# Gated two-layer graph network on one core: half of the first expert up-projection as three rounded products, one logits product and one constant moved

### Which function is being tuned?

```python
# x: (256, 512); e = 16 experts, h = 64
raw_gates = softmax(layernorm(x) @ w_gating)                   # logits: (256, 16)
gate_1, gate_2, dispatch, combine = top2_gating(raw_gates)     # with a capacity for each expert
hidden = relu(einsum('ebcd,edh->ebch', expert_inputs, w1))     # up-projection, 512 -> 16 * 64
expert_outputs = einsum('ebch,ehd->ebcd', hidden, w2)          # down-projection
output = einsum('ebcd,bnec->bnd', expert_outputs, combine)
x = x + output
xn = layernorm(x)                                              # second layer begins
```

### What was edited?

Blocks 4 to 7 of the first up-projection become three rounded products for each chunk. ScalarE copies the high part of the right half of `up0` (four copies of 128x512) ahead of its copies to `yT`, and the high part of `xT` after the exponential of the gates; GpSimd subtracts the low parts: eight of 128x256 for the weights, from when the second normalised tile stands, and eight of 128x128 for `xT`. Block 0 moves ahead of the second tile's logits, block 4 ahead of the positions. `pick` is made after the gates, with a semaphore of its own apart from that of `spread`; it is first read in the second layer.

```diff
--- before.py
+++ after.py
@@ -251,6 +251,7 @@
         hx_biased = sem("hx_biased")
 
         xT_high, xT_low = sem("xT_high"), sem("xT_low")
+        up0_high, up0_low, spread_ready = sem("up0_high"), sem("up0_low"), sem("spread_ready")
         up1_high, up1_low = sem("up1_high"), sem("up1_low")
 
         dve_step, pool_step = sem("dve_step"), sem("pool_step")
@@ -354,16 +355,42 @@
                 pool.wait_ge(mix_scaled, t + 1)
                 nc.gpsimd.tensor_tensor(mixed[:, t, :], mixed[:, t, :], x_rows[:, t, :], ALU.add).then_inc(mix_ready, 1)
             roots(2)
+
+            def xT_low_part(t, i, n):
+                cols = slice(t * P, (t + 1) * P)
+                pool.wait_ge(xT_ready[t], i + 1)
+                pool.wait_ge(xT_high, n)
+                for c in range(C):
+                    ins = nc.gpsimd.tensor_tensor(xT_lo[:, c, cols], xT[:, c, cols], xT_hi[:, c, cols].bitcast(f32),
+                                                  ALU.subtract)
+                ins.then_inc(xT_low, 1)
+
+            w = Weight("up0")
+            pool.wait_ge(xn_ready, 2 * T)
+            for c in range(C):
+                pool.wait_ge(up0_high, c + 1)
+                for o in range(0, D, N):
+                    cols = slice(D + o, D + o + N)
+                    nc.gpsimd.tensor_tensor(w.low(c)[:, cols], w.at(c, D + o, D + o + N),
+                                            high[2 * c + 1][:, o:o + N].bitcast(f32), ALU.subtract).then_inc(up0_low, 1)
+            for t in range(T):
+                xT_low_part(t, 1, t + 1)
             pool.wait_ge(masks_ready, 1)
             then(nc.gpsimd.memset(spread[:, :, :, :].bitcast(f32), 0.0))
-            for p in (0, LOW):
-                fill(spread[p:p + EXPERTS[0], :, :, :], 0, [[-2, 8], [-1, 2], [0, FF]], 1)
+            fill(spread[0:EXPERTS[0], :, :, :], 0, [[-2, 8], [-1, 2], [0, FF]], 1)
+            low = spread[LOW:LOW + EXPERTS[0], :, :, :]
+            nc.gpsimd.affine_select(out=low, in_=low.bitcast(f32), compare_op=ALU.not_equal,
+                                    fill=1.0, base=0, pattern=[[-2, 8], [-1, 2], [0, FF]], channel_multiplier=1)\
+                .then_inc(spread_ready, 1)
+            pool.wait_ge(spread_ready, 1)
+            pool.wait_ge(gate_ready, 1)
             then(nc.gpsimd.memset(pick[:, :, :].bitcast(f32), 0.0))
             fill(pick[0:2 * H, :, :], 0, [[-1, 2 * H], [0, P]], 1)
             low = pick[LOW:LOW + 2 * H, :, :]
             nc.gpsimd.affine_select(out=low, in_=low.bitcast(f32), compare_op=ALU.not_equal,
                                     fill=1.0, base=0, pattern=[[-1, 2 * H], [0, P]], channel_multiplier=1)\
                 .then_inc(selectors_ready, 1)
+            pool.wait_ge(selectors_ready, 1)
             roots(3)
             pool.wait_ge(xT_full, 6)
             nc.gpsimd.tensor_scalar(xn[:, :, :], xn[:, :, :], -1.0, None, ALU.add).then_inc(xn_less_one, 1)
@@ -394,7 +421,7 @@
                 cols = slice(t * P, (t + 1) * P)
                 pool.wait_ge(xn_ready, 4 * T + T)
                 pool.wait_ge(xT_ready[t], 5)
-                pool.wait_ge(xT_high, T + t + 1)
+                pool.wait_ge(xT_high, 2 * T + t + 1)
                 for c in range(C):
                     ins = nc.gpsimd.tensor_tensor(xT_lo[:, c, cols], xT[:, c, cols], xT_hi[:, c, cols].bitcast(f32),
                                                   ALU.subtract)
@@ -497,6 +524,10 @@
                 act.wait_ge(qT_full, j + 1)
                 copy(qT[:, 2 * j:2 * j + 2, :], bank[4 + j][:, :].rearrange("p (c n) -> p c n", c=2))\
                     .then_inc(qT_ready, 1)
+            w = Weight("up0")
+            for c in range(C):
+                act.wait_ge(*arrived(w.unit(c)))
+                copy(high[2 * c + 1], w.at(c, D)).then_inc(up0_high, 1)
             yT_part(0, (4, 5))
             walk_high()
             copy(count[:, :, :], bank[3][:, :].rearrange("p (c n) -> p c n", c=T)).then_inc(count_ready, 1)
@@ -516,6 +547,13 @@
                 copy(high[slot], w.at(c)).then_inc(w_high, 1)
 
             gate_exp(prob[:, :, :], lg[:, :, :], 0)
+
+            def xT_high_part(t, i):
+                act.wait_ge(xT_ready[t], i + 1)
+                copy(xT_hi[:, :, t * P:(t + 1) * P], xT[:, :, t * P:(t + 1) * P]).then_inc(xT_high, 1)
+
+            for t in range(T):
+                xT_high_part(t, 1)
             for m in range(8):
                 if m == 6:
                     gateT_part(0, 6)
@@ -557,13 +595,9 @@
             xT_part(2, 4)
 
 
-            def xT_high_part(t, i=2):
-                act.wait_ge(xT_ready[t], i + 1)
-                copy(xT_hi[:, :, t * P:(t + 1) * P], xT[:, :, t * P:(t + 1) * P]).then_inc(xT_high, 1)
-
-            xT_high_part(0)
+            xT_high_part(0, 2)
             hx_part(0)
-            xT_high_part(1)
+            xT_high_part(1, 2)
             act.wait_ge(wa_full, 2)
             copy(wa[:, 1:C:2, 2 * H:A2], bank[7][:, 0:C * A2].rearrange("p (c n) -> p c n", c=C)[:, 1:C:2, 2 * H:A2])\
                 .then_inc(wa_ready, 1)
@@ -1080,7 +1114,7 @@
             def xT_low_part(t):
                 cols = slice(t * P, (t + 1) * P)
                 dve.wait_ge(xT_ready[t], 3)
-                dve.wait_ge(xT_high, t + 1)
+                dve.wait_ge(xT_high, T + t + 1)
                 V.tensor_tensor(xT_lo[:, :, cols], xT[:, :, cols], xT_hi[:, :, cols].bitcast(f32), ALU.subtract)\
                     .then_inc(xT_low, 1)
 
@@ -1443,7 +1477,7 @@
             def up_split(m, part=range(C)):
                 w, cols = Weight("up1"), slice(m * P, (m + 1) * P)
                 dst = half(m // 2, m % 2)
-                pe.wait_ge(xT_low, 2 * T)
+                pe.wait_ge(xT_low, 3 * T)
                 for c in part:
                     pe.wait_ge(up1_low, (C - 1) * (c + 1))
                     mm(dst, high[c][:, cols], xT_hi[:, c, :], start=c == 0, stop=False)
@@ -1451,6 +1485,19 @@
                     ins = mm(dst, w.low(c)[:, cols], xT_hi[:, c, :], start=False, stop=c == C - 1)
                 if m % 2 and C - 1 in part:
                     ins.then_inc(up_full, 1)
+
+            def up0_split(m0, m1):
+                w = Weight("up0")
+                pe.wait_ge(xT_low, T)
+                for m in range(m0, m1):
+                    dst, o = half(m // 2, m % 2), (m - C) * P
+                    for c in range(C):
+                        pe.wait_ge(up0_low, 2 * c + 2)
+                        mm(dst, high[2 * c + 1][:, o:o + P], xT_hi[:, c, :], start=c == 0, stop=False)
+                        mm(dst, high[2 * c + 1][:, o:o + P], xT_lo[:, c, :], start=False, stop=False)
+                        ins = mm(dst, w.low(c)[:, D + o:D + o + P], xT_hi[:, c, :], start=False, stop=c == C - 1)
+                    if m % 2:
+                        ins.then_inc(up_full, 1)
 
             def down(name, t, dst, k, L, opened, part=None):
                 w = Weight(name)
@@ -1468,7 +1515,7 @@
             def rows_split(name, dst, t, chunks=range(C)):
                 w, (slot, low_ready, count) = Weight(name), SPLIT[name]
                 cols = slice(t * P, (t + 1) * P)
-                pe.wait_ge(xT_low, t + 1)
+                pe.wait_ge(xT_low, T + t + 1)
                 for c in chunks:
                     pe.wait_ge(low_ready, count + c + 1)
                     mm(dst, xT_hi[:, c, cols], high[slot + c], start=c == 0, stop=False)
@@ -1591,16 +1638,19 @@
                 ins = nc.tensor.transpose(bank[6][:, kc * A2:kc * A2 + 2 * H], waT[:, kc * P:(kc + 1) * P],
                                           ident[0:2 * H, 0:2 * H])
             ins.then_inc(wa_full, 1)
+            pe.wait_ge(sum_made, 2)
+            pe.wait_ge(xT_ready[1], 2)
+            up("up0", 0, 1)
             logits(7, 0, 1, (1,))
-            pe.wait_ge(sum_made, 2)
-            up("up0", 0, 4)
+            up("up0", 1, 4)
+            up0_split(4, 5)
             positions(0, 7)
-            up("up0", 4, 6)
+            up0_split(5, 6)
             gate_rows(0, 6)
-            up("up0", 6, 7)
-            pe.wait_ge(selectors_ready, 1)
+            up0_split(6, 7)
+            pe.wait_ge(spread_ready, 1)
             gate_spread(0, (4, 5, 7, 6))
-            up("up0", 7, 8)
+            up0_split(7, 8)
             down("down0", 0, bank[0][:, :], 8, 0, False)
             down("down0", 1, bank[1][:, :], 8, 0, False, range(0, 5))
             xT_made(2, xn, (4, 1), (0,))
@@ -1635,6 +1685,7 @@
 
             pe.wait_ge(alT_ready, 1)
             pe.wait_ge(wa_ready, 2)
+            pe.wait_ge(selectors_ready, 1)
             for j in range(2):
                 broadcast(PAIR[j], 2 * j, alT, src_full)
             rows_split("q1", bank[5][:, :], 0, (2, 3)).then_inc(q_full, 1)
```

### What did one profiled run look like?

The page is one execution under the profiler, slowest core; times in us unless marked ns, Lnnn a source line. Parts: engine busy times, 40 slices in busy tenths (PEclk is TensorE's granted clock), DMA queues, the critical chain, the costliest instruction groups (busy, mean ns, idle before and its releaser), DMA issues.

```text
span 197.9 us, 2765 instructions
## 1 busy us (share of the span) xinstructions
PE 190.8 (96%) x907; PEld 128.8 (65%) x907; DVE 141.1 (71%) x428; ACT 70.8 (36%) x166; POOL 47.9 (24%) x72
## 2 busy tenths in 40 slices
PE   6999999999999999999999999999998999999993
PEld 4787464775653599864466667789883455498840
DVE  2899889999868561179653797999973688966212
ACT  3456564521421211145013049981246303124400
POOL 5400020000034109800117029000110694134000
PEclk9999999999999999999999999999999999999999
DMA  6999899993506230029000000000008300000002
GB/s 186 363 381 346 247 298 384 420 408 148 198 0 214 89 126 0 0 64 328 32 0 3 0 2 0 3 0 0 0 7 286 136 0 0 0 5 0 0 2 106
DMA packets 8958, 23.65 MB, mean 120 GB/s; under 512 B 2408, under 2 KB 2408, under 8 KB 8944
## 3 DMA queue, kind: packets, MB, share of 16 engines
q1 hardware_dynamic: 8656, 23.42, 33.2%
q10 hardware_dynamic: 288, 0.07, 0.2%
HBM read 22.95 MB, written 0.52 MB: 119 GB/s over the span
## 4 chain that ended last, share of the span: by engine, by line
PE 89%; DVE 7%; issue 1%; POOL 1%; ACT 1%; POOLq 0%; DVEq 0%
PE bank L1320 15%; PE bank L1346 10%; PE bank L1438 8%; PE bank L1462 8%; PE bank L1357 7%; PE bank L1395 7%; PE bank L1505 5%; PE bank L1520 4%; PE bank L1401 3%; PE bank L1474 3%; PE bank L1334 2%; PE bank L1476 2%; PE bank L1475 2%; PE bank L1584 2%; PE bank L1386 2%; DVE raw_r L756 1%
## 5 line engine op out<-in xcount | busy, mean ns | idle before, releaser
L1346 PE MATMUL bank<-raw,xT 128*128 128x512 f32 x56 | 25.0, 594 | 0.0
L1462 PE MATMUL bank<-raw,ring 128*128 128x512 f32 x48 | 21.3, 592 | 0.0
L334 POOL TENSOR_TENSOR rstd<-veps,minus_half 128x1 f32<-128x1 f32 x12 | 7.9, 660 | 50.5 <-DVE veps L666 47.9
L921 DVE TENSOR_SCALAR ring<-iota_bf,edges,radix 128x128 bf16<-128x128 bf16 x64 | 17.5, 312 | 0.1
L1346 PEld LDWEIGHTS bank<-raw,xT 128*128 128x128 f32 x56 | 10.2, 190 | 11.2 <-issue 11.0
L1438 PE MATMUL bank<-xT,raw 128*128 128x256 f32 x72 | 16.7, 384 | 0.0
L1462 PEld LDWEIGHTS bank<-raw,ring 128*128 128x128 f32 x48 | 9.0, 190 | 9.7 <-issue 9.6
L1357 PE MATMUL bank<-xT,raw 128*128 128x256 f32 x64 | 15.1, 386 | 0.2 <-issue 0.2
L1395 PE MATMUL bank<-raw,yT 128*128 128x512 f32 x32 | 14.5, 594 | 0.0
L1438 PEld LDWEIGHTS bank<-xT,raw 128*128 128x128 f32 x72 | 13.3, 190 | 1.7
L478 ACT ACTIVATE ring<-iota_bf,turn 128x256 bf16<-128x256 bf16 x32 | 13.2, 499 | 2.7 <-PE bank L1520 2.7
(11 more groups left out here) (300 smaller groups left out, 399.5 us busy)
## 6 DMA issues: line engine op xcount, KB each, us to landing
raw<-in_up SPq DMA_DIRECT2D x6, 512.0 KB, 11.0
raw<-in_down SPq DMA_DIRECT2D x6, 512.0 KB, 14.7
raw<-in_k SPq DMA_DIRECT2D x4, 512.0 KB, 5.2
raw<-in_q SPq DMA_DIRECT2D x4, 512.0 KB, 5.7
raw<-in_v SPq DMA_DIRECT2D x4, 512.0 KB, 6.9
raw<-in_out SPq DMA_DIRECT2D x4, 512.0 KB, 5.1
raw<-in_gat SPq DMA_DIRECT2D x4, 512.0 KB, 10.7
raw<-in_gnn SPq DMA_DIRECT2D x2, 512.0 KB, 10.6
```

Source lines behind the costliest of these rows:

```text
L921: ins = V.tensor_scalar(onehot[:, j % RING, 0:P], iota_bf[:, 0:P], edges[:, 0, j:j + 1], radix[:, j:j + 1], ALU.is_equal, ALU.mult)
L1346: ins = mm(bank[banks[t]][:, :], xT_at(c, t), w.at(c), start=c == 0, stop=c == C - 1)
L1462: ins = mm(dst, hid[:, m, cols], w.at(m), start=m == 0 and not opened, stop=m == k - 1)
```

### What were the times without the change?

| what | value |
| --- | --- |
| measured, median of 3 (range) | 200.03 us (199.57 to 201.6) |
| time of the profiled execution | 199.58 us |
| its span | 197.9 us |
| PE busy | 190.8 us (96%) |
| DVE, ACT, POOL busy | 141.1, 70.8, 47.9 us |
| share of PE in the chain that ended last | 89% |
| granted TensorE clock | 0.999 |
| second normalised tile `xn` written by DVE | 66.29 us, 0.55 us long |
| logits less their peak, on DVE (`lg`) | 70.29 us, 0.19 us long |
| exponential of the gates on ACT | 70.51 us, 0.23 us long |
| last `mask` on DVE | 73.56 us, 0.19 us long |
| ACT idle ahead of the copy to `yT` at 48.74 us | 5.87 us |
| `gate` on DVE | 79.08 us, 0.19 us long |
| `spread` on POOL: memset, two selections | 0.94 us at 73.81, 2.46 us for both at 74.90 |
| `pick` on POOL: memset, two selections | 1.80, 2.00, 2.00 us, from 77.42 to 83.50 us |

### What was expected?

TensorE was taken to bound the kernel where the change acts. Four rounded blocks save 1.2 us on its path, less 0.1 us for low parts just in time, giving 198.9 us, range 197.9 to 200.3.

### What happened to the run time?

Run time went down by 0.85%.

The changed kernel took 199.04 us, the kernel before 201.5 us beside it (medians of 20 executions each); the ratio by which they are compared is 0.9915, 95% interval 0.9886 to 0.9943, so 0.9% faster. Executions of both kernels fall into two groups about 2 us apart by TensorE's mean granted clock, and the medians above mix them, so their quotient, 0.988, is another; compared within a group (changed 198.1 and 200.2 us; before 199.8 and 201.6 us) the gain is 1.6 and 1.4 us. For these 20 executions of the kernel before only the times are on record, and they are grouped by them; beside the experiments, where its clock is on record too, it took 199.7 to 200.2 us in the one group and 201.0 to 202.1 in the other.

What follows compares the result with a forecast made beforehand.

Steps and rivals of the forecast that it cites:

- TensorE bounds this stretch: Between the second tile's logits and the down-projection TensorE shows no idle time, so the second layer should start 1.2 us earlier.
- The size of a block: Up-projection blocks 4 to 7: 1.77 us each in float32, about 1.48 as twelve rounded records; four save 1.2 us.
- without the entries: Aside on the four rounded blocks: without the four entries they would save about 1.5 us, not 1.2.
- Just in time: GpSimd's low parts of xT end near 77 us, block 4 begins near 76.9; 0.1 us taken off for it.
- the way to the other side: Later logits delay GpSimd; TensorE stands 2 to 3 us ahead of block 4, again ahead of spread; about 201.5 us.
- The moves: Reordering around the up-projection blocks adds no work itself; with block 0 ahead, the logits end some 1.8 us later.

### Why was the prediction right?

**The main cause.** The forecast was 198.9 us from 200.03, 0.6% less; measured was 0.9% less (interval 0.6 to 1.1%), and 1.6 and 1.4 us within each of the two groups by clock. The gain comes from TensorE's own time in the four up-projection blocks: as three rounded products they take 6.21 us, as float32 7.28. The stretch from the transposes of `wa` to the down-projection (the stage) fell from 17.56 to 16.24 us. With the logits product and `pick` put back to their old places and the rounded products kept, it was again 16.24 us; with the new order alone and all blocks in float32 it was 17.49; with two rounded blocks in place of four it was 16.87.

**Where the number agrees by luck.** The forecast of 198.9 us and the median of 199.04 are close, but the executions lie in two groups by TensorE's granted clock, ten at 197.9 to 198.3 us and ten at 199.8 to 200.6, and the median is a value between them that none took. The forecast started from 200.03 us, a time of the quicker group, and in that group the changed kernel took 198.1 us. So the mechanism was right, and the size was forecast too small: 1.1 us against 1.6 at an equal clock.

**TensorE bounds this stretch.** The forecast said so from a timeline without idle time, and it held: the kernel with two rounded blocks kept about half of the stage's gain, and the one with four had 1.25 us of its 1.32 at the second layer's first transposes, since what follows hangs on block 7.

**The size of a block.** The forecast took 1.77 us for a float32 block and 1.48 for a rounded one, 1.2 us for four. The rounded ones took 1.50 to 1.60 us: block 4 pays 0.30 us from its first record to its second, and each of the others 0.20 to 0.23, where records inside a block follow each other at 0.12. The float32 blocks that stand alone between small products had taken 1.91 and 1.83, more than 1.77. On average a rounded block took 0.07 us more than forecast and a float32 one 0.05 more, so the errors nearly cancel: 1.07 us. (The forecast's aside that without the entries four blocks would save about 1.5 us comes to 1.4 at 0.118 us a record.) Blocks 0 to 3 with the logits (0.18 us) and the transposed gates (0.08) were another 0.25 us shorter from start to start, which the forecast had not counted, and which makes 1.32. This too belongs to the rounded products and not to the new order: blocks 0 to 3 took 6.81 us, not 6.98, in the kernel with the logits and `pick` at their old places, where a rounded block follows them directly. Where a float32 block follows them, with two rounded blocks, the time from the stage's begin to the positions was 9.63 us, as with the new order alone.

The Trainium skill, "FP8 and Floating Point Precision", section "TensorE Precision Notes", says that true float32 goes through the array in four passes, high and low parts of both factors crossed. Three products leave out low x low; an estimate from that alone is that a chunk falls to three quarters. The trace is near it: a float32 chunk of 128x256 takes about 0.44 us (3.54 us for eight), three rounded records of 0.118 us take 0.35, which is 0.80 of it.

**Just in time.** The forecast had GpSimd's low parts ready near 77 us, block 4 wanting them at 76.9, and took 0.1 us off for it. They were ready at 76.19 us, 0.2 us ahead of block 4 at 76.39: the eight subtractions of 128x256 took 0.69 us each, and those of `xT` followed one another without a gap, 3.35 us for all eight, since ScalarE's copies were both there by 73.2. TensorE did not wait there, so the 0.1 us taken off was not paid. `spread` stood at 79.68 us and was wanted at 82.25. With GpSimd made 3.0 us later ahead of the low parts of `xT`, TensorE stood 2.50 us, the stage was 5.9 us longer than the changed kernel's in the profiled execution, and the kernel took 203.9 us, slower than before. So the way to the other side that the forecast named (waits ahead of block 4 and of the spread, 201.5 us) is real. Where the mean clock stayed at 1.00, in two executions, the one wait gave 201.5 and 201.7 us; in the others it cost more, since the forecast had counted the wait and not the lower clock behind it.

**The moves.** The forecast said that the reordering itself adds no work, and put no gain on it. That holds inside the stage to 0.1 us. Behind it, the kernel with the logits and `pick` at their old places had PE wait 0.55 us for the second layer's `xn` where the changed one waits 0.20, because GpSimd started its root 0.66 us after the start of the variance's last step, not 0.31, in both of its traces. Among executions at the upper mean clock it took 198.8 us in place of 198.1. Which of the two moves does that, and how, wasn't tried; in the kernel before, where both are at their old places as well, the same distance is 0.23 us.

**What is left.** The second layer started 1.25 us earlier, counted from the stage's begin (96.43 - 68.67 = 27.76 us against 97.97 - 68.96 = 29.01). The profiled spans differ by 1.5 us; the changed kernel's execution also reached the stage 0.3 us sooner, and the traces of the kernels here reach it at 68.7 to 69.3 us with no clear order, so that part isn't put down to the change. What makes the difference of 1.6 us at an equal clock out of the 1.25 us isn't shown.

**How much more there is.** Little, on this path. With a third of the rounded records left out, 1.9 us of TensorE's time, only 0.2 to 0.4 us reached the end: TensorE waited 0.52 us for the gates and 1.11 us for `xn`. VectorE's chain from block 7 to the second layer ties with TensorE's (10.7 us from the start of ScalarE's last relu to the start of the write of `xn`, before and after; it was close before the change too, with `xn` written up to 97.92 us and TensorE at its transposes at 97.97). And that chain did begin 0.95 us earlier with those records left out, but lost 0.91 us in two scalings that now ran beside GpSimd's last selection for `pick`, which the change had put after the gates. So the place of `pick` would be the next thing to try; that was not run.

### What carries over to other kernels?

Where TensorE shows no idle time, the price of a float32 product against three rounded ones can be read from records of both kinds in the same trace; the first rounded record of a block cost 0.08 to 0.18 us more than the others here, and what the neighbours gained from start to start was of the same size. What decides is whether the engines that make the low parts are in time: look up their end against the record that wants it, and count a wait on TensorE at more than its length, as the 2.50 us here that came with 3.1 us more behind it in the profiled execution. Once TensorE's time is cut, look first for the chain that ran level with it, here VectorE's low weights and layer norm, before cutting further, and look what work of a third engine has been moved beside it.

### What did the runs show of the hardware that was not expected?

- TensorE's clock. A wait of 2.50 us was followed by about 6 us at 1.2 GHz (granted clock 0.50), though the engine was busy at once again, from 79.29 us, and its records were still at full pace until 80.0. And in a good part of the executions (10 of 20 of the changed kernel, 10 of 25 and later 15 of 23 of the kernel before, 7 of 10 without the third product, 1 of 10 with two rounded blocks) the mean clock was 0.990, not 0.999, and the time 1.2 to 2.1 us longer. In the profiled execution of the kernel without the third product, which is one of these, the granted clock was 1.00 to 104 us, 0.73 from 104 to 106, 0.50 from 106 to 108 and 0.92 from 108 to 110. Ahead of it stood waits of 1.11 us and some 0.35 us for `xn`; but the profiled execution of the changed kernel had waits of 0.20 and 0.36 us there and kept 1.00, as others of it did not. What tips it from one execution to the next isn't shown. The Trainium skill, "TensorE: Matmul & The Clock Gate", section "What's actually happening", puts the lower level down to how busy the engine has been and says that the time of the change varies from run to run; the two levels and the variation agree with these rows.
- GpSimd slows VectorE. While GpSimd subtracted, VectorE's operations on two SBUF tensors in the gating took 0.41 us (`mask`) and 0.38 us (`prob`), not 0.19 as before; and the two float32 scalings from SBUF beside a 2 us selection took 1.79 us, not 0.88. The Trainium skill, "GPSIMD Engine Reference", section "Specifications", says that GpSimd shares its SBUF interfaces with VectorE, and names contention with VectorE's instructions that have two SBUF inputs or run in a 2-port performance mode. For two inputs the trace agrees, by `mask`; whether the scalings ran in such a mode the trace doesn't say. It depends on GpSimd's operation too: beside the two added memsets of `pick`, in the kernel with the late low parts, a `mask` took its 0.19 us, while casts from one input took 0.41 and 0.73, not 0.17. That VectorE slows GpSimd in turn isn't shown: the selection beside the scalings took its 2.00 us. Here the gates' chain had the time: the masks stood at 75.82 us, and their products came at 77.99.
